# The last batch of a graph-attention kernel: when x of the batch before it is added, and how its sum is begun

### What is the reference?

```python
NONGT, H, NEG = 20, 16, -9e15                 # B 16, N 512, F 512, dh 32
vcq = concatenate([v, where(v.sum(-1) == 0, 0, q)], -1)
self_feat = vcq @ W_self.T + b_self
output = self_feat
for d in range(2):
    A = adj if d == 0 else swapaxes(adj, 1, 2)
    A = A[:, :, :NONGT, :]                    # 11 labels to an edge
    cond, vb = A.sum(-1), A @ w_bias + b_bias
    kv = self_feat[:, :NONGT]
    qh = (self_feat @ Wq[d].T + bq[d]).reshape(B, N, H, dh)
    kh = (kv @ Wk[d].T + bk[d]).reshape(B, NONGT, H, dh)
    aff = einsum('bnhd,bmhd->bnhm', qh, kh) / sqrt(dh)
    aff = where(cond[:, :, None] > 0, aff, NEG) + vb[:, :, None]
    w = softmax(aff, -1)
    out_t = einsum('bnhm,bmf->bnhf', w, kv)
    output += (einsum('bnhf,hgf->bnhg', out_t, Wout[d]) + bout[d]).reshape(B, N, F)
return v + relu(output)
```

### What was edited?

x is added to batch 14 right after GpSimd's second subtraction of the last batch, and no longer behind `value_rest`. The last sums are begun by two products with a rounded identity, of `sfh` and of `sfl`, in place of one fp32 product with `sff`. `bosum` is no longer added to `sff`: chunk 0 gets it in the rectifier, and for chunks 1 to 3 ScalarE adds it to x, and VectorE computes max(sum, -bosum) + (x + bosum).

```diff
--- before.py
+++ after.py
@@ -63,6 +63,7 @@
         w1h, w1l = sb("w1h", [P, FC, F], F32R), sb("w1l", [P, FC, F], F32R)
         wq = sb("wq", [P, HG, D, F])
         ident = sb("ident", [P, P])
+        identr, nbo = sb("identr", [P, P], F32R), sb("nbo", [P, HG])
         wb = sb("wb", [P, L + 1])
         qb = sb("qb", [P, FC, B])
         bself = sb("bself", [P, FC])
@@ -153,7 +154,7 @@
         s_small, s_late, s_q_in, s_w2, s_kvx = sem("small_in"), sem("small_late_in"), sem("q_in"), sem("w2_in"), sem("kvx_in")
         s_w1 = [sem("w1_in0"), sem("w1_in1"), sem("w1_in2"), sem("w1_in3")]
         s_wk = [sem("wk_in0"), sem("wk_in1"), sem("wk_in2"), sem("wk_in3")]
-        s_wo, s_wq, s_id = sem("wo_in"), sem("wq_in"), sem("ident_in")
+        s_wo, s_wq, s_id, s_idr = sem("wo_in"), sem("wq_in"), sem("ident_in"), sem("ident_rounded")
         s_zero, s_w1h, s_w1l, s_kvh, s_kvl = sem("zeroed"), sem("w1_high"), sem("w1_low"), sem("kvx_high"), sem("kvx_low")
         s_wkh, s_wkl, s_woh, s_wol = sem("wk_high"), sem("wk_low"), sem("wo_high"), sem("wo_low")
         s_onesr, s_one, s_q, s_qrow, s_qt, s_qb = (sem("ones_set"), sem("one_set"), sem("q_ready"), sem("q_rows"),
@@ -625,8 +626,9 @@
             def start_sum(b, slot, j):
 
                 pe.wait_ge(s_z, b * T + (T - 1 if j < 2 else T + j - 2))
-                pe.wait_ge(s_bs, j + 1)
-                nc.tensor.matmul(pv_bank(b, j), ident[:], sff[b % 3][:, j, :], start=True, stop=False)
+                pe.wait_ge(s_idr, 1)
+                nc.tensor.matmul(pv_bank(b, j), identr[:], sfh[:, j, :], start=True, stop=False)
+                nc.tensor.matmul(pv_bank(b, j), identr[:], sfl[:, j, :], start=False, stop=False)
 
             def attend_rest(b, slot):
                 pe.wait_ge(s_vr, b + 1)
@@ -769,15 +771,17 @@
                 act.wait_ge(s_u, b * HG + (j + 1))
                 nc.scalar.activation(sff[b % 3][:, j, :], sff[b % 3][:, j, :], ACT.Relu, bias=bosum[:, j:j + 1]).then_inc(s_relu, 1)
 
-            def add_bosum(b, slot, j):
-                if j == 0:
-                    act.wait_ge(s_sfl2, (b + 1) * (FC - FL))
-                    act.wait_ge(s_sfl, (b + 1) * FL)
-                nc.scalar.activation(sff[b % 3][:, j, :], sff[b % 3][:, j, :], ACT.Identity, bias=bosum[:, j:j + 1]).then_inc(s_bs, 1)
+            def x_plus_bosum(b):
+                for c in (FC - 2, FC - 1):
+                    act.wait_ge(*x_lows(b, c))
+                nc.scalar.activation(identr[:], ident[:], ACT.Copy).then_inc(s_idr, 1)
+                nc.scalar.activation(nbo[:], bosum[:], ACT.Copy, scale=-1.0).then_inc(s_bs, 1)
+                for j in range(1, HG):
+                    nc.scalar.activation(x[:, j, :], x[:, j, :], ACT.Identity, bias=bosum[:, j:j + 1]).then_inc(s_bs, 1)
 
             def last_relu(b, slot, j):
                 act.wait_ge(s_pv, b * HG + (j + 1))
-                nc.scalar.activation(sff[b % 3][:, j, :], pv_bank(b, j), ACT.Relu).then_inc(s_relu, 1)
+                nc.scalar.activation(sff[b % 3][:, j, :], pv_bank(b, j), ACT.Relu, bias=bosum[:, j:j + 1]).then_inc(s_relu, 1)
 
             def copy_values(c, d):
                 r, nr = v_chunks[c]
@@ -896,8 +900,7 @@
                 elif ahead >= 1 and b > 0:
                     next_labels(n, 0)
                 if ahead == 0:
-                    for j in range(HG):
-                        add_bosum(b, slot, j)
+                    x_plus_bosum(b)
                 exponential(b, slot, 1)
                 if ahead >= 1 and b > 0:
                     next_labels(n, 0 if next_g else 1)
@@ -1007,7 +1010,8 @@
 
             def last_out(b, slot, j):
                 dve.wait_ge(s_pv, b * HG + (j + 1))
-                nc.vector.scalar_tensor_tensor(sff[b % 3][:, j, :], pv_bank(b, j), 0.0, x[:, j, :], ALU.max, ALU.add).then_inc(s_y3, 1)
+                dve.wait_ge(s_bs, j + 1)
+                nc.vector.scalar_tensor_tensor(sff[b % 3][:, j, :], pv_bank(b, j), nbo[:, j:j + 1], x[:, j, :], ALU.max, ALU.add).then_inc(s_y3, 1)
 
             def add_sf(b, slot, j):
                 dve.wait_ge(s_pv, b * HG + (j + 1))
@@ -1333,6 +1337,9 @@
                     normalise_rest(b, slot, 0)
                     normalise(b, slot, 0)
                     sub_max(b, slot, 1)
+                    if ahead == 0:
+                        pool.wait_ge(s_ya, (b - 1) * 16)
+                        add_x(b - 1)
                     if ahead >= 1:
                         x_low(n, 2)
                 sub_max(b, slot, 2)
@@ -1346,7 +1353,7 @@
                 if ahead >= 1:
                     normalise(b, slot, 3)
                 value_rest(b)
-                if b > 0:
+                if b > 0 and ahead >= 1:
                     add_x(b - 1)
                 if ahead >= 1:
                     for f in range(FC - FL):
```

### Where does the old version spend its time?

How to read it: one execution, slowest core, us unless ns; L and a number is a source line. 1 busy time by engine, 2 the same in 40 slices (tenths; PEclk the granted TensorE clock), 3 DMA queues, 4 the chain that set the end, 5 groups by cost and what they waited for, 6 DMA issues and landing times.

```text
span 603.1 us, 11305 instructions
## 1 busy us (share of the span) xinstructions
PE 584.7 (97%) x4303; PEld 497.1 (82%) x4303; DVE 452.2 (75%) x654; ACT 412.2 (68%) x829; POOL 439.8 (73%) x400
## 2 busy tenths in 40 slices
PE   8999999999999999999999999999999999999991
PEld 6987897988888888888887798988888888889870
DVE  4896777779687778868497877788786868777681
ACT  5648655887777797767668686769767676767440
POOL 0221299866898985898976689898769999668760
PEclk9999999999999999999999999999999999999997
DMA  8975425264766757374857558494829574850507
GB/s 313 431 284 163 110 81 183 102 175 128 222 177 206 178 163 218 95 203 114 256 150 201 159 165 217 116 254 137 231 66 258 129 239 146 236 147 26 143 4 210
DMA packets 42868, 106.06 MB, mean 176 GB/s; under 512 B 12478, under 2 KB 26302, under 8 KB 36414
## 3 DMA queue, kind: packets, MB, share of 16 engines
q1 hardware_dynamic: 40654, 89.61, 46.4%
q0 software_dynamic: 2160, 15.73, 13.4%
HBM read 85.84 MB, written 19.47 MB: 175 GB/s over the span
## 4 chain that ended last, share of the span: by engine, by line
PE 77%; DMA 6%; DVE 5%; POOL 5%; ACT 2%; SPq 2%; issue 2%; POOLq 0%
PE aff L581 31%; PE gen L512 8%; PE gen L514 8%; PE gen L513 8%; PE aff L548 7%; PE tp L595 4%; DMA msk<-in_mask 3%; PE gen L641 2%; PE gen L651 2%; POOL z L1273 2%; DMA sff<-in_x 2%; PE tp L512 1%; DMA nz_scratch<-nzc 1%; PE gen L595 1%; PE tp L513 1%
## 5 line engine op out<-in xcount | busy, mean ns | idle before, releaser
L1273 POOL TENSOR_TENSOR z<-z,mx 128x640 f32<-128x640 f32 x63 | 87.1, 1383 | 48.0 <-DVE mx L1032 48.0
L581 PE MATMUL aff<-gh,sfh 128*128 128x320 f32 x504 | 117.9, 315 | 0.5 <-DVE z L1030 0.5
L581 PE MATMUL aff<-gh,sfl 128*128 128x320 f32 x504 | 114.7, 309 | 0.0
L581 PE MATMUL aff<-gl,sfh 128*128 128x320 f32 x504 | 114.7, 309 | 0.0
L1261 POOL TENSOR_TENSOR z<-cb,bx 128x640 f32<-128x640 f32 x64 | 102.1, 1695 | 11.1 <-PE tp L514 10.2
L880 ACT ACTIVATE z<-z 128x640 f32<-128x640 f32 x63 | 46.6, 740 | 87.0 <-POOL z L1273 86.2
L512 PE MATMUL gen<-xh,w1h 128*128 128x512 f32 x256 | 104.3, 407 | 0.1
L514 PE MATMUL gen<-xh,w1l 128*128 128x512 f32 x256 | 101.2, 395 | 0.0
L513 PE MATMUL gen<-xl,w1h 128*128 128x512 f32 x256 | 101.2, 395 | 0.0
L581 PEld LDWEIGHTS aff<-gh,sfh 128*128 128x128 f32 x504 | 83.1, 188 | 13.7 <-issue 12.8
L1258 POOL TENSOR_TENSOR sfl<-sff,sfh 128x512 fp32r<-128x512 f32 x48 | 64.6, 1477 | 40.8 <-ACT sfh L747 40.8
(11 more groups left out here) (160 smaller groups left out, 1122.4 us busy)
## 6 DMA issues: line engine op xcount, KB each, us to landing
x<-in_x SPq DMA_DIRECT2D x16, 1024.0 KB, 7.1
xn<-in_xn SPq DMA_DIRECT2D x31, 512.0 KB, 6.7
sff<-in_x POOLq DMA_DIRECT2D x15, 1024.0 KB, 9.9
out_y<-sff SPq DMA_DIRECT2D x15, 1024.0 KB, 4.5
msk<-in_mask SPq DMA_DIRECT2D x16, 880.0 KB, 9.8
cb<-c_scratch SPq DMA_DIRECT2D x16, 320.0 KB, 4.8
nz<-nz_scratch SPq DMA_DIRECT2D x16, 256.0 KB, 3.4
wkT<-in_wkT SPq DMA_DIRECT2D x4, 512.0 KB, 7.9
```

The lines of the kernel that those rows point to most:

```text
L581: mm = nc.tensor.matmul(aff[:, t % 2, half, 0:SH], s, g[:, b - starts[group(b)], f, half * SH:(half + 1) * SH], start=(f == 0 and i == 0), ...
L1273: nc.gpsimd.tensor_tensor(zt(slot, t), zt(slot, t), heads(mx, t, M), ALU.subtract).then_inc(s_sub, 1)
```

### How long did it take before?

| what | us |
|---|---|
| time, three runs | 603.12, 603.16, 602.01 |
| the profiled execution's own time | 605.1 |
| its span in the trace | 603.1 |
| TensorE busy / VectorE / GpSimd / ScalarE | 584.7 / 452.2 / 439.8 / 412.2 |
| batch 14 rectified on ScalarE (L770) until | 573.72 |
| `bosum` added to the last `sff` (L776), four chunks | 573.62 to 576.17 |
| TensorE's `start_sum` (L629), chunks 0 and 1, then 2 and 3 | 1.88 and 1.88 |
| a whole batch's store from issue to landing, median of 15 | 4.5 |
| last additions of VectorE (L1010) until | 591.63 |

### What was predicted before the run?

The kernel was taken to end on stores queued behind batch 14's, which waits for a late adding transfer. Arithmetic ending at 591.6, the fourth store near 592.1 and 4.2 us more give 596.3 us, between 594.7 and 598.2.

### Did it help?

New time over old: 0.9891, so faster.

| | before | after |
|---|---|---|
| time, median of 4 runs (us) | 602.93 (602.01 to 603.16) | 595.35 (594.58 to 599.93) |
| span of the profiled execution | 603.1 | 592.9 |
| first half-tile addition of the last scores on VectorE | 579.55 | 577.06 |
| from there to the end of the span ("the tail") | 23.55 | 15.84 |
| last addition of the output ends | 591.63 | 589.34 |

The ratio is 0.9891, with a 95% interval of 0.9847 to 0.9934. The two profiled executions differ by more than the change: 2.5 us of their 10.2 us had been lost before the tail began, for a reason told at the end. So the tail, from VectorE's first half-tile addition of the last scores to the end of the span, is the measure in what follows. It was cut from 23.55 (603.1 - 579.55) to 15.84 us (592.9 - 577.06), by 7.7 us.

What follows compares the result with a forecast made beforehand.

Steps and rivals of the forecast that it cites:

- the earlier transfer: Adding x to batch 14, issued on GpSimd after the subtraction ending at 576.4 instead of at 586.55, lands at about 586.
- off the path: Rounded products on TensorE, ScalarE's writes, the rectifier's bias and the last additions' scalar operand were claimed to cost no time.
- The sum: End of kernel: arithmetic ends at 591.6, fourth store out near 592.1, then 4.2 us, giving 596.3, 6.8 us less.
- The rival of the forecast: GpSimd's next subtraction is held until the transfer lands, 578.6 to some 586.3; chain moves 7.7 us, 604 us; slower 0.03.
- The arithmetic ends as before: The last additions into the output tile were claimed to end at 591.6 us, unchanged.
- the fourth store: Last of batch 15's four output stores, claimed to go out near 592.1 in place of 598.9.
- The last store's issue to the end: From the last output store's issue to the span's end, claimed to need the old 4.2 us (598.9 to 603.1).
- 1 us more for crowding: Last stores overlapping the end of batch 14's store could cost 1 us more than the 596.3 us.

### Why was the prediction right?

The forecast was 596.3 us, between 594.7 and 598.2; it came to 595.35. It held that the kernel ends on stores which stand in the queue behind batch 14's, that the earlier transfer frees them, and that the rest of the change is off the path. The kernel before did not end on arithmetic: its last addition was done 11.5 us before the end of the span, and SyncE's queue stood still until the transfer that adds x to batch 14 had landed. The main cause of the gain is that this transfer is issued 10.3 us earlier against the start of the tail (7.0 us behind it before, 3.25 us ahead of it after). The early issue alone took 595.77 us against 603.63; the rest of the change alone took 604.8, no gain.

**Some luck in the number.** The sum starts from the 603.1 us of a span and ends in 596.3 us of span, and a time is about 2 us longer than the span of its execution. The profiled execution before took 605.1 us, so the same sum gives it 598.3, outside the range. That 603.1 is also the median of the times before is chance. What the sum holds is the difference, 6.8 us, and by that it is to be judged: the medians differ by 7.6, the tails by 7.7.

**GpSimd is not held by its transfer.** The rival of the forecast, 604 us, needed GpSimd's next subtraction to wait until the transfer had landed. In the trace after, the issue lasts from 573.81 to 574.69 and the subtraction starts at 576.12, released by VectorE, more than 5 us before batch 14's store, which waits for that transfer, goes out (581.72). The transfer took 7.9 us, where the forecast had it land 9.6 us behind its issue (576.4 to about 586); so batch 14's store went out 6.3 us ahead of the last four, and not the 4.4 that were forecast (586 to 590.4).

**The arithmetic ends as before.** It was forecast to cost nothing, and it costs 0.2 us: from the start of the tail to the last addition it took 12.08 us before and 12.28 after. The three additions on VectorE take 744 ns each with the scalar from a tile where they took 680, and the rectifier 687 in place of 597. The early issue alone keeps the shorter forms.

**The stores.** The forecast put the fourth store 0.5 us behind the last addition; it went out 0.3 us behind it, where it had been 7.3 us. This is 7.0 of the 7.7 us. The last store's issue to the end was taken over at the old 4.2 us; it was 3.3. That is the term that was mis-sized, by 0.9 us, and the forecast had allowed 1 us more for crowding, not less: the old figure had been measured while four stores queued behind batch 14's 1 MB. With this store left out of the kernel before, the tail fell by 2.6 us, an issue from 1.01 to 0.44 us, and the last issue to the end from 4.2 to 3.4. 7.0 + 0.9 - 0.2 is the 7.7 us of the tail; the medians differ by 7.6. The Trainium skill, page "DMA: Bandwidth & Descriptors", section "Anatomy of one DMA", puts the fixed part of a transfer that GpSimd issues at about 2 us and the rest at its bytes over 436 GB/s. Taken over to these stores, which SyncE issues, that gives an estimate of 2.6 us for 256 KB. The trace comes near it with batch 14's store out of the way (median 2.5 us), and not in the crowd (4.6).

**The slope and its end.** With the issue at a place between, 5.0 us ahead of the old one, the tail was shorter by 5.5 us, and the last four stores began as soon as the arithmetic let them (10.9 us into the tail in both). Moving the issue 5.3 us further brought 2.2 us more, all of it crowding: batch 14's 1 MB then goes out 6.2 us ahead of the four in place of 1.0. Storing the last batch first, with the transfer left late, brought 2.0 us: it still had to land, and 1 MB then had to go out.

**Off the path was right for the duration, and missed a side effect.** The rounded products took TensorE time that was followed by a wait for GpSimd, as the forecast said, and so brought no time. They lengthened that wait from 0.7 to about 2.0 us. In two of the five traces with the rounded products issued once the granted clock then fell in the last value products (2.09 us for eight of them in place of 1.14), and the arithmetic ended about 1.5 us later; in none of the eight traces with plain or doubled products did it. Among executions with the early transfer, mean clocks of 0.995 or less stood in 7 of 18 with the rounded products once, against 0 of 30 with plain ones or the rounded ones twice. These counts speak for the idle time as the cause but do not show it: the mean clock is an indirect sign, no two traces of one and the same kernel show it with and without the fall, and the medians do not resolve its cost.

### What carries over to other kernels?

At the end of a kernel, ask what the last queue stands on, not what the last engine computes: an in-order store queue can be held by a transfer that was ready to be issued long before. Take the price of the last stores from a place where nothing is queued ahead of them, since both an issue and a landing grew in the crowd here. It is not enough that the earlier store is out first: one that went out 1 us ahead still cost the last four 2.2 us, and one 6 us ahead cost nothing that the traces show. Making an engine faster just before a wait brought nothing here, and on TensorE it may cost the clock of the work behind the wait.

### What did the runs show of the hardware?

**A transfer that is sometimes late, and a 3 us step in the time.** The body of the kernel, up to the tail, took from 576.5 to 582.0 us in traces of kernels that do not differ there. The wait of VectorE for a mask load makes most of it. In the waits view of the kernel before:

```profile
DVE cond L1024 <- DMA msk<-in_mask: 3.4, 1, 3.4
```

and in that of the early transfer alone in its second run, where the body took 582.0 us:

```profile
DVE cond L1024 <- DMA msk<-in_mask: 7.0, 2, 3.6
```

The whole change's profiled execution has no such row. The load of 880 KB issued near 287 us landed after 14.7 to 15.1 us in the four traces where VectorE waited there, and after 8.1 to 11.2 us in eight others. Later loads of the mask do the same: VectorE waited for one of them 2.7 us in two traces (between 360 and 450 us), and 3.4 us in the last one above (between 450 and 540 us), whose 7.0 us hold both. The load near 287 us shares the DMA engines with a 1 MB load, a load of rows and the adding transfer, and why it falls behind in some executions stays open. It is not the change's: it stands in the kernel before, too.

**The granted clock can fall within a tail.** It was seen to fall before TensorE's last products were done (means of 0.65 over 3 us and 0.50 over 2) in two of five traces in which TensorE had waited 2.0 us for GpSimd just before, and in none of eight in which it had waited 0.7 us or less. That the wait is the cause is argued from this, not shown.

**An adding transfer lands later than a plain store of the same 1 MB.** The transfer that adds x to batch 14 took 7.8 to 8.2 us from issue to landing when issued at one of the two earlier places and 9.0 to 9.3 at the late one, with GpSimd held for 0.88 us; whole stores of 1 MB landed in a median of 4.5 us.

**Operands from a tile cost a little.** VectorE's addition of 128x512 elements took 744 ns with its scalar from a tile and 680 with a constant; ScalarE's rectifier took 687 ns with a bias from a tile and 597 without.
